# Third key tile of a masked attention: mask matmuls left out, exponentials cleared by VectorE in SBUF; ScalarE makes the high half of the split of x

## The chip, the cores and the metric

One core of a Trainium2 chip runs the whole program. The metric is the device time of one execution in microseconds (us). Engines are named as in the profile: PE (TensorE) multiplies matrices from SBUF into the eight banks of PSUM, DVE (VectorE) and ACT (ScalarE) work element by element, POOL (GpSimd) does some additions, and SP (SyncE) issues transfers. Each engine works through its own instructions in order and waits for the others by semaphores.

## The reference, cut to what matters

There are 16 batches of 512 rows by 256 features. Layer 0 is a graph convolution with a normalised adjacency matrix, layer 1 an attention with 8 heads of 32 features whose scores are masked by the same adjacency, and both have a residual and a layer norm.

```
norm_adj = adj * d[:, None] * d[None, :]                 # d = 1/sqrt(row sum)
x = layernorm(x + norm_adj @ (x @ w_gcn) + b_gcn)
q, k, v = split(x @ w_qkv)                               # 8 heads of 32
attn = softmax(where(adj == 0, -inf, q @ k.T * scale))
o = (attn @ v) @ w_proj + b_proj
x = layernorm(x + o + layernorm(o) * gamma + beta)
```

## The kernel before

**Two passes over the scores.** Every batch has 32 score tiles of 128 rows by 512 columns (8 heads, 4 tiles each). In the first pass `score` (L462) makes a tile with the queries on the partitions, in one of two PSUM banks; DVE's `mask_and_max` (L805) adds the mask, takes each row's minimum of the negated scores and leaves the result in `neg_s`; ACT's `exp_row` (L607) takes the exponential in place and its row sum. From these come the softmax's constants, which DVE's `c_column` and `c_row_copy` (L795) and a small transpose on PE (`transpose_c`, L470) turn into two more rows of `q_stack`. In the second pass `score_t` makes the scores again, keys on the partitions: a matmul of `negmask_t` by an identity (L482) puts the mask into a bank, and a second one (L486) adds keys times queries and the constants. ACT's `exp_t` (L599) writes the exponential, by now the final weight, into `pt`. PE's `weigh` (L499) multiplies it by `v`. A unit of the second pass is two heads of one key tile m; a batch has 16 units, four in each of four key tiles m over both groups g of four heads, and `score_t` and `exp_t` do one unit in a slot. Three PSUM banks serve the second pass, so the second half of a unit needs the bank whose exponential was the first half of the unit before it.

**The loop.** A step takes one batch forward at every stage, so that step i works on five batches at once: the graph convolution of batch i+2, its layer norm and q, k, v of batch i+1, first-pass scores of batch i, second pass of batch i-1 and the rest of it, projection and last layer norms of batch i-2. A step has 16 slots, s = 0 to 15, and the order inside a slot is written out by hand in the `step` function of every engine. In slot s PE does one unit of `score_t`, then two score tiles, numbers 2s and 2s+1, then a block of 12 or 6 matmuls of other stages; in slots 1, 5, 9 and 13 also two calls of `weigh`. DVE does some remainders first, then `mask_and_max` of tiles 2s and 2s+1, then statistics and norms. ACT does `exp_row` of tile 2s-2, some copies, `exp_row` of tile 2s-1, then `exp_t`.

**Who waits for whom.** With two banks for the first pass, PE may make tiles 2s+2 and 2s+3 only after DVE has done tiles 2s and 2s+1. DVE's tile k needs `exp_row` of tile k-3, since `neg_s` has three buffers. `split_x` on DVE makes `x_hi` (L724) and `x_lo` (L726), 128 by 256, for four row tiles in slots 1, 3, 5 and 6; `aggregate` (L363) on PE needs all of them in slot 9. The other splits are shared: ACT makes the rounded high half (`z_hi`, `yt_hi`, `ot_hi` L590, `stage_hi` L578) and DVE the rest of it (`ot_lo` L752, `stage_lo` L767). The last layer norm has a chain over both engines: `ln3_stats` in slot 11 on DVE, `inverse_root` (L623, L625) in slot 12 on ACT just ahead of `exp_t`. SP loads the two halves of x in turn into the one buffer `x_raw`.

Of the kernel before, what the change touches and what calls it, by code (L numbers as in the profile page):

```python
# [5 lines left out]
def gcn_attention_resnorm_kernel(nc: bass.Bass, x, adj, w_gcn, b_gcn, w_qkv, w_proj, b_proj, ln_gamma, ln_beta, out):  # L6
# [30 lines left out]
    H = G * J  # L37
    SCALE = float(HD) ** -0.5
    EPS = 1e-5
    NEG = -1e30  # L40
    KS = 3 * HD
    KC = KS + 2
    SLOTS = 16
# [1 line left out]
    TILES = G * QUAD  # L45
    UNITS = TILES // 2
    ST_BANKS = 3
    MS_RING, PT_RING = 3, 6
    LN1_STEPS, LN2_STEPS = 12, 32
    LOADS = 3 * 16  # L50
# [9 lines left out]
    def live(b):  # L60
        return not isinstance(b, int) or 0 <= b < B

    def parity(b):
        return (b if isinstance(b, int) else b[1]) % 2
# [4 lines left out]
    def upto(per, b, k):  # L69

        return per * b + k if isinstance(b, int) else b[0] * (2 * per) + (per * b[1] + k)
# [14 lines left out]
    with ExitStack() as ctx:  # L86
# [3 lines left out]
        def sem(name):  # L90
            return ctx.enter_context(nc.semaphore(name))
# [70 lines left out]

        x_hi_set, x_split, z_lo_set, yt_lo_set, qk_lo_set, ot_lo_set = (
            sem(n) for n in ("x_hi_set", "x_split", "z_lo_set", "yt_lo_set", "qk_lo_set", "ot_lo_set"))
        row_max, c_step, c_rows_set, ln1_step, y_set, ln2_step, res_set = (
            sem(n) for n in ("row_max", "c_step", "c_rows_set", "ln1_step", "y_set", "ln2_step", "res_set"))
        yb_set, xb_set, yo_set = sem("yb_set"), sem("xb_set"), sem("yo_set")
# [40 lines left out]
        def column(k):  # L208
            g, t, j = score_tile(k)
            return g * QUAD + j * T + t  # L210
# [7 lines left out]
        def st_bank(u, n):  # L218

            turn = 2 * u + n  # L220
            return ST + turn % ST_BANKS, max(h for h in range(turn - 2 * ST_BANKS, turn)
                                             if h % (2 * UNITS) % ST_BANKS == turn % ST_BANKS)

        def unit_of_slot(i, s):

# [100 lines left out]
        def _(pe):  # L326
# [147 lines left out]
            def score_t(b, u):  # L474

                if live(b):
                    g, m, p = u // (2 * T), u // 2 % T, u % 2
                    for n in range(2):
                        h = g * J + 2 * p + n
                        bank, before = st_bank(u, n)  # L480
                        wait(pe, p_exp, upto(2 * UNITS, b, before + 1))
                        nc.tensor.matmul(ps[:, bank, :], ident_b[:, :], negmask_t[:, m, :], start=True, stop=False)  # L482
                        if u % (2 * T) == 0 and n == 0:
                            pe.wait_ge(ones_loaded, 4 * 16)
                            pe.wait_ge(c_loaded[g], upto(32, b, 32))
                        nc.tensor.matmul(ps[:, bank, :], k_stack[parity(b)][0:KC, h, m * P:(m + 1) * P],  # L486
                                         q_stack[parity(b)][0:KC, h, :], start=False, stop=True).then_inc(st_made, 1)

            def weigh(b, g, m):

                if live(b):
                    if m == 0:
                        wait(pe, ot_lo_set, upto(G, b, g))
                        pe.wait_ge(v_set, upto(2, b, 2))
                    pe.wait_ge(p_exp, upto(2 * UNITS, b, 2 * (g * 2 * T + 2 * m + 2)))
                    for j in range(J):
                        u = b * UNITS + g * 2 * T + 2 * m + j // 2
                        h = g * J + j
                        last = nc.tensor.matmul(ps[j * HD:(j + 1) * HD, AV, :], v[:, parity(b), m, h * HD:(h + 1) * HD],  # L499
                                                pt[:, u % PT_RING, j % 2, :], start=m == 0, stop=m == T - 1)  # L500
                    last.then_inc(av_made, 1)
# [40 lines left out]
        def _(act):  # L542
# [12 lines left out]
            for n, (hi, _, raw) in enumerate(weights):  # L555
                if n == 1:
                    act.wait_ge(w_loaded, 16 * 5)
                nc.scalar.activation(hi, raw, ACT.Copy).then_inc(w_hi_set, 1)

            def z_hi_part(b, c):  # L560
                if live(b):
# [74 lines left out]
            def step(i):  # L636
                first, front, last, back = minus(i, -2), minus(i, -1), minus(i, 1), minus(i, 2)
                for s in range(SLOTS):
                    exp_row(i if s else last, (2 * s - 2) % TILES)

                    if s == 0 and i != 0:
                        qk_hi(i, 1, 1)
                    if s in (1, 2):
                        v_copy(i, s - 1)
                    if s in (3, 4) and i == 0:
                        qk_hi(0, 1, s - 3)
                    if s == 5:
                        yt_hi_part(front, 0)
                        yt_hi_part(front, 1)
                    if s in (7, 8):  # L650
                        qk_hi(front, 0, s - 7)
                    if s == 13 and not filling(i):
                        qk_hi(front, 1, 0)
                    if s in (6, 14):
                        ot_round(last, (s - 6) // 8)
                    exp_row(i if s else last, (2 * s - 1) % TILES)
                    if s in (10, 12):
                        z_hi_part(first, (s - 10) // 2)
                    if s == 1:
                        inverse_root(front, 0)  # L660
                    if s == 7 and i != B:
                        inverse_root(back, 1)
                    if s == 12 and i != B:
                        inverse_root(back, 2)
                    exp_t(*unit_of_slot(i, s))
                    if s in (5, 9) and i == B:
                        inverse_root(back, s // 4)
                    if s in (8, 9) and filling(i):
                        load_third(0, 0, s - 8)
                    if s == 0:  # L670
                        ln_sum(last, 1)
                    if s == 8:
                        ln_sum(i, 0)
# [5 lines left out]
        def _(dve):  # L679
# [37 lines left out]
            def split_x(b, t):  # L717
                if live(b):
                    if t == 0:
                        wait(dve, gcn_sum, upto(2, b, 0))  # L720
                    if t % 2 == 0:
                        dve.wait_ge(*x_ready(b, t // 2))
                    raw = x_tiles(b, t // 2)[:, t % 2, :]
                    nc.vector.tensor_scalar(x_hi[:, t, :], raw, d_inv[:, t:t + 1], None, ALU.mult).then_inc(x_hi_set, 1)  # L724
                    dve.wait_ge(x_hi_set, upto(T, b, t + 1))
                    nc.vector.scalar_tensor_tensor(x_lo[:, t, :], raw, d_inv[:, t:t + 1], x_hi[:, t, :].bitcast(f32),  # L726
                                                   ALU.mult, ALU.subtract).then_inc(x_split, 1)
# [69 lines left out]
            def mask_and_max(b, k):  # L797

                if live(b):
                    g, t, j = score_tile(k)  # L800
                    made, free = ahead(dve, upto(TILES, b, k + 1)), ahead(dve, upto(TILES, b, k - MS_RING + 1))
                    dve.wait_ge(consts_made, 3)
                    dve.wait_ge(sa_made, made)
                    wait(dve, row_exp, free)
                    nc.vector.tensor_tensor_reduce(  # L805
                        out=neg_s[:, (b * TILES + k) % MS_RING, :], in0=ps[:, SA + (k if k < 4 else k + 1 if k < 20 else k + 2) % 2, :],
                        in1=negmask[:, t, :], scale=-1.0, scalar=3e38, op0=ALU.add, op1=ALU.min,
                        accum_out=neg_max[:, parity(b), column(k):column(k) + 1]).then_inc(row_max, 1)

            def tile_stats(n, chain, src, tiles):  # L810
                for t in tiles:
# [76 lines left out]
            def step(i):  # L888
                first, front, last, back = minus(i, -2), minus(i, -1), minus(i, 1), minus(i, 2)
                for s in range(SLOTS):  # L890
# [40 lines left out]
                        ln3_stats(back)  # L931
                    if s == (9 if i == B else 13):
                        ln3_finish(back)
                    if s in (1, 3, 5, 6) and not (first_step(i) and s < 5):
                        split_x(minus(i, -2), (1, 3, 5, 6).index(s))
                    if s == 6 and first_step(i):
                        make_mask_t()
                    if s == 12 and first_step(i):
# [10 lines left out]
        def _(pool):  # L949
# [37 lines left out]
            def add_beta(b, h):  # L987

                if live(b):
                    if h == 0:  # L990
                        pool.wait_ge(y_set, upto(T, b, T))
                    wait(pool, ln2_step, upto(LN2_STEPS, minus(b, 2), 16 + 4 * h))
                    pool.wait_ge(c_step, upto(3 * G, b, 3))
                    tiles = slice(2 * h, 2 * h + 2)
                    nc.gpsimd.tensor_tensor(yb[:, parity(b), tiles, :], y[:, parity(b), tiles, :],  # L995
                                            beta[:, :].unsqueeze(1).to_broadcast([P, 2, D]), ALU.add).then_inc(yb_set, 1)
# [36 lines left out]
```

## Time and profile before

| | us |
|---|---|
| median of 3 runs | 916.64 (915.9 to 916.73) |
| profiled execution | 918.33 |
| its span, first to last instruction | 916.5 |
| PE busy | 859.3 (94%) |
| DVE busy | 757.8 (83%) |
| ACT busy | 748.7 (82%) |
| one step in the steady part (12 of them) | 52.7 |

The profile is of one execution. Busy times overlap between engines. Matmuls are pipelined, so one's duration is longer than what it adds to the stream: that is the distance between two starts. The same holds on ACT and DVE, where the next instruction starts some 0.1 us before the record of the one ahead of it ends. A group of instructions has its time of start first in the timeline.

### The profile page before, as it was taken

How to read it: one execution, taken by the hardware profiler on the slowest of the kernel's cores; microseconds unless marked ns; L12 is line 12 of the kernel's file. 1: busy time of each engine (PE TensorE's matmuls, PEld its weight loads, DVE VectorE, ACT ScalarE, POOL GpSimd, SP SyncE). 2: the span in 40 equal slices, each digit the busy share in tenths (PEclk: the TensorE clock that was granted, in tenths of full speed). 3: DMA queues.
4: the chain of work that ended last, by engine and by line, in shares of the span. 5: the costliest groups of instructions: out<-in, count | busy, mean ns of one | idle time of the engine just before them, and what ended most of it. 6: DMA issues, size and time to landing. Idle time of an engine off the chain costs nothing. (4 is left out here: it accounts for less than half of the span.)

```text
span 916.5 us, 15603 instructions
## 1 busy us (share of the span) xinstructions
PE 859.3 (94%) x4684; PEld 553.2 (60%) x4684; DVE 757.8 (83%) x2384; ACT 748.7 (82%) x1875; POOL 132.1 (14%) x114
## 2 busy tenths in 40 slices
PE   5779999999999999999999999999999999979792
PEld 4657557566665766566666756666575666636341
DVE  6687867889888888998888889888888898786855
ACT  4158898889888888888888898888888898889861
POOL 4111011101111110211111011111111010111111
PEclk9989999999999999999999999999999999999997
DMA  5244132341414333141523315141332413141001
GB/s 175 60 102 116 47 97 55 77 110 48 105 48 105 82 82 94 46 125 39 122 54 82 94 50 136 47 106 48 82 93 70 116 48 93 36 123 41 25 1 46
DMA packets 49187, 71.59 MB, mean 78 GB/s; under 512 B 5328, under 2 KB 23760, under 8 KB 49104
## 3 DMA queue, kind: packets, MB, share of 16 engines
q1 hardware_dynamic: 48816, 70.08, 30.5%
q8 instruction: 38, 0.62, 0.3%
q10 hardware_dynamic: 288, 0.52, 0.3%
q14 instruction: 45, 0.37, 0.1%
HBM read 11.27 MB, written 8.39 MB: 21 GB/s over the span
## 5 line engine op out<-in xcount | busy, mean ns | idle before, releaser
L607 ACT ACTIVATE neg_s<-neg_s,neg_max 128x512 f32<-128x512 f32 x512 | 370.0, 725 | 77.2 <-DVE neg_max L805 76.6
L805 DVE CUSTOM_DVE_ANT_0 neg_s<-ps,negmask 128x512 f32<-128x512 f32 x512 | 331.6, 685 | 37.7 <-PE ps L462 15.0
L599 ACT ACTIVATE pt<-ps 128x512 f32<-128x512 f32 x512 | 274.3, 592 | 6.8 <-PE ps L486 6.6
L486 PE MATMUL ps<-q_stack,k_stack 98*128 98x512 f32 x512 | 270.7, 584 | 0.0
L482 PE MATMUL ps<-negmask_t,ident_b 128*128 128x512 bf16 x512 | 199.4, 389 | 12.6 <-ACT pt L599 12.6
L462 PE MATMUL ps<-k_stack,q_stack 96*128 96x512 f32 x512 | 172.9, 411 | 6.6 <-DVE neg_max L805 3.9
L482 PEld LDWEIGHTS ps<-negmask_t,ident_b 128*128 128x128 bf16 x512 | 49.3, 96 | 133.9 <-issue 69.9
L499 PE MATMUL ps<-pt,v 128*32 128x512 f32 x1024 | 126.2, 611 | 0.0
L462 PEld LDWEIGHTS ps<-k_stack,q_stack 96*128 96x128 f32 x512 | 97.8, 192 | 42.7 <-DVE neg_max L805 18.3
L486 PEld LDWEIGHTS ps<-q_stack,k_stack 98*128 98x128 f32 x512 | 102.6, 200 | 0.5
L607 ACT ACTIVATION_READ_ACCUMULATOR neg_s<-neg_s,neg_max 128x1 f32 x512 | 101.8, 199 | 0.0
L995 POOL TENSOR_TENSOR yb<-y,beta 128x512 f32<-128x512 f32 x32 | 41.1, 1286 | 285.2 <-DVE c_parts L786 211.8
L984 POOL TENSOR_TENSOR yb<-yb,o 128x512 f32<-128x512 f32 x30 | 38.5, 1283 | 277.5 <-DVE o L748 277.5
L767 DVE SCALAR_TENSOR_TENSOR stage_lo<-ps,stage_hi 128x512 fp32r<-128x512 f32 x64 | 44.1, 690 | 27.8 <-ACT stage_hi L578 27.8
L967 POOL TENSOR_TENSOR xb<-x_raw,bias_g 128x512 f32<-128x512 f32 x30 | 38.6, 1287 | 181.4 <-DVE y L737 141.8
L499 PEld LDWEIGHTS ps<-pt,v 128*32 128x32 f32 x1024 | 27.0, 110 | 61.9 <-issue 59.3
L363 PE MATMUL ps<-at_hi,x_hi 128*128 128x512 f32 x128 | 52.7, 412 | 4.7 <-DVE at_lo L689 2.7
L331 PE MATMUL ps<-yt_hi,wq_hi 128*128 128x512 f32 x128 | 51.7, 404 | 1.7 <-DVE yt_lo L752 1.7
L331 PE MATMUL ps<-yt_hi,wq_lo 128*128 128x512 f32 x128 | 51.4, 401 | 0.0
L331 PE MATMUL ps<-yt_lo,wq_hi 128*128 128x512 f32 x128 | 51.2, 400 | 0.0
L363 PE MATMUL ps<-at_hi,x_lo 128*128 128x512 f32 x128 | 50.8, 397 | 0.0
L363 PE MATMUL ps<-at_lo,x_hi 128*128 128x512 f32 x128 | 50.6, 395 | 0.0
(102 smaller groups left out, 1394.6 us busy)
## 6 DMA issues: line engine op xcount, KB each, us to landing
k_stack<-stage_hi SPq DMA_DIRECT2D x64, 256.0 KB, 3.6
q_stack<-stage_hi SPq DMA_DIRECT2D x63, 256.0 KB, 3.8
q_stack<-stage_lo SPq DMA_DIRECT2D x32, 256.0 KB, 3.7
k_stack<-stage_lo SPq DMA_DIRECT2D x31, 256.0 KB, 4.1
x_raw<-in_x SPq DMA_DIRECT2D x30, 256.0 KB, 3.7
out<-o SPq DMA_DIRECT2D x15, 512.0 KB, 3.3
pt<-in_adj SPq DMA_DIRECT2D x2, 512.0 KB, 4.5
q_stack<-c_rows SPq DMA_DIRECT2D x64, 8.0 KB, 1.8
```

What stands on the lines that cost most here:

```text
L331: last = nc.tensor.matmul(dst, a, b, start=n == 0, stop=n == len(terms) - 1)
L363: last = nc.tensor.matmul(ps[:, misc_bank(c), :], p, q, start=half == 0 and n == 0, stop=half == 1 and n == len(terms) - 1)
L462: nc.tensor.matmul(ps[:, SA + turn % 2, :], q_stack[parity(b)][0:KS, g * J + j, t * P:(t + 1) * P], k_stack[parity(b)][0:KS, g * J + j, :] ...
L482: nc.tensor.matmul(ps[:, bank, :], ident_b[:, :], negmask_t[:, m, :], start=True, stop=False)
L486: nc.tensor.matmul(ps[:, bank, :], k_stack[parity(b)][0:KC, h, m * P:(m + 1) * P], q_stack[parity(b)][0:KC, h, :], start=False, stop=True) ...
L499: last = nc.tensor.matmul(ps[j * HD:(j + 1) * HD, AV, :], v[:, parity(b), m, h * HD:(h + 1) * HD], pt[:, u % PT_RING, j % 2, :], start=m = ...
L599: nc.scalar.activation(pt[:, (b * UNITS + u) % PT_RING, n, :], ps[:, st_bank(u, n)[0], :], ACT.Exp).then_inc(p_exp, 1)
L607: nc.scalar.activation(neg_s[:, (b * TILES + k) % MS_RING, :], neg_s[:, (b * TILES + k) % MS_RING, :], ACT.Exp, bias=neg_max[:, parity(b), ...
L767: nc.vector.scalar_tensor_tensor(stage_lo[:, which, :], ps[:, misc_bank(2 * g + which), :], (SCALE, 1.0)[which], stage_hi[:, which, :].bit ...
L805: nc.vector.tensor_tensor_reduce(out=neg_s[:, (b * TILES + k) % MS_RING, :], in0=ps[:, SA + (k if k < 4 else k + 1 if k < 20 else k + 2) % ...
L967: nc.gpsimd.tensor_tensor(xb[:, 2 * h:2 * h + 2, :], x_tiles(b, h), bias_g[:, :].unsqueeze(1).to_broadcast([P, 2, D]), ALU.add).then_inc(x ...
L995: nc.gpsimd.tensor_tensor(yb[:, parity(b), tiles, :], y[:, parity(b), tiles, :], beta[:, :].unsqueeze(1).to_broadcast([P, 2, D]), ALU.add) ...
```

## The change

- The mask matmul is left out for the whole third key tile (m = 2): units 4, 5, 12 and 13 of every batch, which `score_t` makes in slots 0, 1, 8 and 9. Their second matmul now starts the bank (`start=True`).
- `mask_late` on DVE clears these exponentials in SBUF: one instruction of 128 by 1024 for each unit takes the smaller of `negmask_t` + 2^100 and the exponential. The mask's value is -2^100 for this, so that the sum is 0 where there is no edge and huge where there is one. It stands at the end of DVE's slots 1, 2, 9 and 10. `weigh` of m = 2 waits for it, in PE's slots 5 and 13.
- `x_hi` comes from ACT (`x_hi_part`), in its slots 0, 2, 5 and 6 ahead of `exp_t`, from batch 1 on. DVE still makes `x_lo`; its last two now stand in slots 6 and 7.
- POOL's `add_beta` waits for the masks of the batch before it.

```diff
@@
-    NEG = -1e30
+    NEG = -2.0 ** 100
+    LATE_M, LATE_P = 2, (0, 1)
@@
+        def masked_late(u):
+            return u // 2 % T == LATE_M and u % 2 in LATE_P
@@
-                        nc.tensor.matmul(ps[:, bank, :], ident_b[:, :], negmask_t[:, m, :], start=True, stop=False)
+                        if not masked_late(u):
+                            nc.tensor.matmul(ps[:, bank, :], ident_b[:, :], negmask_t[:, m, :], start=True, stop=False)
...
-                                         q_stack[parity(b)][0:KC, h, :], start=False, stop=True).then_inc(st_made, 1)
+                                         q_stack[parity(b)][0:KC, h, :], start=masked_late(u), stop=True).then_inc(st_made, 1)
@@
+                    if m == LATE_M:
+                        pe.wait_ge(p_masked, upto(G * len(LATE_P), b, (g + 1) * len(LATE_P)))
@@
+            def x_hi_part(b, t):
+                if live(b):
+                    if t == 0:
+                        wait(act, gcn_sum, upto(2, b, 0))
+                    if t % 2 == 0:
+                        act.wait_ge(*x_ready(b, t // 2))
+                    nc.scalar.activation(x_hi[:, t, :], x_tiles(b, t // 2)[:, t % 2, :], ACT.Copy,
+                                         scale=d_inv[:, t:t + 1]).then_inc(x_hi_set, 1)
@@
+                    if s in (0, 2, 5, 6) and not first_step(i):
+                        x_hi_part(first, (0, 2, 5, 6).index(s))
@@
-                    nc.vector.tensor_scalar(x_hi[:, t, :], raw, d_inv[:, t:t + 1], None, ALU.mult).then_inc(x_hi_set, 1)
+                    if b == 0:
+                        nc.vector.tensor_scalar(x_hi[:, t, :], raw, d_inv[:, t:t + 1], None, ALU.mult).then_inc(x_hi_set, 1)
@@
+            def mask_late(b, g, p):
+                if live(b):
+                    u = g * 2 * T + 2 * LATE_M + p
+                    unit = pt[:, (b * UNITS + u) % PT_RING, :, :]
+                    dve.wait_ge(consts_made, 3)
+                    dve.wait_ge(p_exp, upto(2 * UNITS, b, 2 * u + 2))
+                    nc.vector.scalar_tensor_tensor(unit, negmask_t[:, LATE_M, :].unsqueeze(1).to_broadcast([P, 2, N]), -NEG,
+                                                   unit, ALU.add, ALU.min).then_inc(p_masked, 1)
@@
-                    if s in (1, 3, 5, 6) and not (first_step(i) and s < 5):
-                        split_x(minus(i, -2), (1, 3, 5, 6).index(s))
+                    if s in (1, 3, 6, 7) and not (first_step(i) and s < 5):
+                        split_x(minus(i, -2), (1, 3, 6, 7).index(s))
+                    if s % 8 in (1, 2)[:len(LATE_P)]:
+                        mask_late(last, s // 8, s % 8 - 1)
@@
+                    wait(pool, p_masked, upto(G * len(LATE_P), b, 0))
```

On DVE, from the end of slot 1 to the first tile of slot 3, this stands before (L805 is a score tile, L795 the copy of the constants that opens slot 2, and the last four rows are the norm of y, behind which slot 3 begins):

```order
L805 ISA neg_max 128x1
L724 TENSOR_SCALAR x_hi<-x_raw,d_inv 128x256
L726 SCALAR_TENSOR_TENSOR x_lo<-x_raw,d_inv,x_hi 128x256
L795 CAST c_rows<-ps 32x128
L805 ISA neg_s,neg_max<-ps,negmask 128x512
L805 ISA neg_max 128x1
L805 ISA neg_s,neg_max<-ps,negmask 128x512
L805 ISA neg_max 128x1
L826 TENSOR_TENSOR rstd0<-root0 128x4
L828 SCALAR_TENSOR_TENSOR rstd0<-rstd0,var_eps0 128x4
L831 SCALAR_TENSOR_TENSOR rstd0<-rstd0,root0 128x4
L847 TENSOR_SCALAR y<-y,mean_var0,rstd0 128x256 x4
```

The same stretch with the change, where L839 is the new instruction, L827 the score tile, L817 the copy of the constants and L879 the norm of y:

```order
L748 SCALAR_TENSOR_TENSOR x_lo<-x_raw,d_inv,x_hi 128x256
L839 SCALAR_TENSOR_TENSOR pt<-negmask_t,pt 128x1024
L817 CAST c_rows<-ps 32x128
L827 ISA neg_s,neg_max<-ps,negmask 128x512
L827 ISA neg_max 128x1
L827 ISA neg_s,neg_max<-ps,negmask 128x512
L827 ISA neg_max 128x1
L858 TENSOR_TENSOR rstd0<-root0 128x4
L860 SCALAR_TENSOR_TENSOR rstd0<-rstd0,var_eps0 128x4
L863 SCALAR_TENSOR_TENSOR rstd0<-rstd0,root0 128x4
L879 TENSOR_SCALAR y<-y,mean_var0,rstd0 128x256 x4
L839 SCALAR_TENSOR_TENSOR pt<-negmask_t,pt 128x1024
```

One mask (slot 1) stands ahead of the copy of the constants, in the place of an `x_hi`, and one (slot 2) between the norm of y and slot 3, where nothing is taken away.

On ACT, slots 5 and 6 before: L607 is `exp_row`, L568 the high half of y transposed, L590 `ot_hi`, L599 `exp_t`.

```order
L607 ACTIVATE neg_s,sums<-neg_s,neg_max 128x512
L568 ACTIVATE yt_hi<-ps 128x512 x2
L607 ACTIVATE neg_s,sums<-neg_s,neg_max 128x512
L599 ACTIVATE pt<-ps 128x512 x2
L607 ACTIVATE neg_s,sums<-neg_s,neg_max 128x512
L590 ACTIVATE ot_hi<-ps 128x512
L607 ACTIVATE neg_s,sums<-neg_s,neg_max 128x512
L599 ACTIVATE pt<-ps 128x512 x2
```

The same slots with the change (L626 is `exp_row`, L587 the high half of y, L609 `ot_hi`, L618 `exp_t`, L576 the new `x_hi`):

```order
L626 ACTIVATE neg_s,sums<-neg_s,neg_max 128x512
L587 ACTIVATE yt_hi<-ps 128x512 x2
L626 ACTIVATE neg_s,sums<-neg_s,neg_max 128x512
L576 ACTIVATE x_hi<-x_raw,d_inv 128x256
L618 ACTIVATE pt<-ps 128x512 x2
L626 ACTIVATE neg_s,sums<-neg_s,neg_max 128x512
L609 ACTIVATE ot_hi<-ps 128x512
L626 ACTIVATE neg_s,sums<-neg_s,neg_max 128x512
L576 ACTIVATE x_hi<-x_raw,d_inv 128x256
L618 ACTIVATE pt<-ps 128x512 x2
```

Each of the two slots has one instruction more, ahead of its `exp_t`.

## Rows read from the trace of the kernel before

**Rows 1.** The page, part 1: busy time, share of span, instructions.

```profile
PE 859.3 (94%) x4684; PEld 553.2 (60%) x4684; DVE 757.8 (83%) x2384; ACT 748.7 (82%) x1875; POOL 132.1 (14%) x114
```

**Rows 2.** Stretches: length, busy time of each engine, granted clock, DMA share, GB/s.

```profile
415.50:468.10 52.60, 52.01 (x292) 33.75 (x290) 46.30 (x148) 45.94 (x116) 7.72 (x6) 1.00 0.33 82
784.30:833.70 49.40, 44.73 (x244) 26.26 (x244) 38.75 (x125) 44.36 (x112) 5.12 (x4) 1.00 0.31 76
```

**Rows 3.** Timeline of PE, one step: start, us, instruction, idle before and releaser.

```profile
411.52 0.63 PE L462 MATMUL ps<-k_stack,q_stack 96*128 96x512 f32 x2
...
416.01 0.39 PE L482 MATMUL ps<-negmask_t,ident_b 128*128 128x512 bf16 x1
...
416.48 0.64 PE L462 MATMUL ps<-k_stack,q_stack 96*128 96x512 f32 x2
...
422.17 0.64 PE L462 MATMUL ps<-k_stack,q_stack 96*128 96x512 f32 x2
...
434.09 1.02 PE L462 MATMUL ps<-k_stack,q_stack 96*128 96x512 f32 x2
...
437.25 0.63 PE L462 MATMUL ps<-k_stack,q_stack 96*128 96x512 f32 x2
...
442.18 0.63 PE L462 MATMUL ps<-k_stack,q_stack 96*128 96x512 f32 x2
...
450.37 0.39 PE L482 MATMUL ps<-negmask_t,ident_b 128*128 128x512 bf16 x1 [0.16 <-ACT pt L599]
...
464.21 0.63 PE L462 MATMUL ps<-k_stack,q_stack 96*128 96x512 f32 x2
```

**Rows 4.** Timeline of DVE, the same step.

```profile
415.77 0.28 DVE L795 CAST c_rows<-ps 32x128 fp32r<-32x128 f32 x1 [1.16 <-PE ps L470]
417.01 0.69 DVE L805 CUSTOM_DVE_ANT_0 neg_s<-ps,negmask 128x512 f32<-128x512 f32 x1 [0.96 <-ACT neg_s L607]
...
420.73 0.68 DVE L805 CUSTOM_DVE_ANT_0 neg_s<-ps,negmask 128x512 f32<-128x512 f32 x1
...
421.95 0.38 DVE L724 TENSOR_SCALAR x_hi<-x_raw,d_inv 128x256 fp32r<-128x256 f32 x1
422.37 0.48 DVE L726 SCALAR_TENSOR_TENSOR x_lo<-x_raw,d_inv,x_hi 128x256 fp32r<-128x256 f32 x1
...
433.25 0.68 DVE L805 CUSTOM_DVE_ANT_0 neg_s<-ps,negmask 128x512 f32<-128x512 f32 x1
...
435.98 0.68 DVE L805 CUSTOM_DVE_ANT_0 neg_s<-ps,negmask 128x512 f32<-128x512 f32 x1
...
442.71 0.69 DVE L805 CUSTOM_DVE_ANT_0 neg_s<-ps,negmask 128x512 f32<-128x512 f32 x1 [0.97 <-PE ps L462]
...
462.15 0.68 DVE L805 CUSTOM_DVE_ANT_0 neg_s<-ps,negmask 128x512 f32<-128x512 f32 x1
```

**Rows 5.** Timeline of ACT, the same step.

```profile
424.09 0.72 ACT L607 ACTIVATE neg_s<-neg_s,neg_max 128x512 f32<-128x512 f32 x1 [0.16 <-DVE neg_max L805]
...
433.98 0.72 ACT L607 ACTIVATE neg_s<-neg_s,neg_max 128x512 f32<-128x512 f32 x1 [0.37 <-DVE neg_max L805]
434.60 0.19 ACT L607 ACTIVATION_READ_ACCUMULATOR neg_s<-neg_s,neg_max 128x1 f32 x1
434.70 0.57 ACT L578 ACTIVATE stage_hi<-ps 128x512 fp32r<-128x512 f32 x1
435.17 0.71 ACT L607 ACTIVATE neg_s<-neg_s,neg_max 128x512 f32<-128x512 f32 x1
...
449.39 0.20 ACT L623 ACTIVATE root<-var_eps 128x4 f32<-128x4 f32 x1 [0.55 <-DVE var_eps L821]
```

**Rows 6.** Groups by line and form: count, busy us, mean ns, idle before.

```profile
L767 DVE SCALAR_TENSOR_TENSOR stage_lo<-ps,stage_hi 128x512 fp32r<-128x512 f32 x64 | 44.1, 690 | 27.8 <-ACT stage_hi L578 27.8
L700 DVE TENSOR_SCALAR negmask_t<-ps 128x2048 bf16<-128x2048 f32 x1 | 2.3, 2276 | 0.0
L694 DVE TENSOR_SCALAR negmask<-pt 128x2048 bf16<-128x2048 f32 x1 | 1.2, 1215 | 0.0
```

More of the change, by code:

```diff
@@ L164, in gcn_attention_resnorm_kernel @@
             sem(n) for n in ("x_hi_set", "x_split", "z_lo_set", "yt_lo_set", "qk_lo_set", "ot_lo_set"))
+        p_masked = sem("p_masked")
         row_max, c_step, c_rows_set, ln1_step, y_set, ln2_step, res_set = (
```

## The prediction

> **What bounds the kernel now.** I read the busy times first: PE is busy for 94% of the span, DVE and ACT for 83% and 82% [rows 1]. In the steady part a step takes 52.7 us, from 411.52 to 464.21 for the same pair of score tiles [rows 3], and in it PE is busy for 52.0, DVE for 46.3 and ACT for 45.9 us, the clock fully granted [rows 2]. By that view PE is the bound and the others have 6 us to spare. The timelines say something narrower. I write S(s) for the start of PE's two score tiles of slot s, and M(s) for the start of DVE's work on them. PE may make those of slot s+1 only when DVE has finished both of slot s. At slot 8 this wait is seen: DVE starts at 433.25, PE's pair starts at 434.09 and takes 1.02 us where it takes 0.64 elsewhere [rows 3, 4]. So its second tile starts at 434.70, and the pair counts as if it had begun undisturbed at 434.47: S(8) = M(7) + 1.22. The next one, S(9) = 437.25, stands 1.27 behind M(8) = 435.98 [rows 3, 4]: PE has 0.05 us to spare there. And S(4) = 422.17 is 1.44 behind M(3) = 420.73, 0.22 to spare. PE is full, but DVE runs right at its heels from slot 2 to slot 9. Only where PE has a long slot (1, 9) does DVE wait: 1.16 us ahead of the copy of the constants and 0.96 ahead of tile 4, and 0.97 ahead of tile 20 [rows 4]. There M is reset to S + 0.53 (416.48 and 417.01; 442.18 and 442.71).
>
> **What the change takes from PE.** A mask matmul and its partner take 0.47 us (416.01 to 416.48) [rows 3], so one is worth 0.23. Eight a step are 1.84 us, 0.46 in each of slots 0, 1, 8 and 9. Over 16 batches that is 29 us if PE alone counted.
>
> **What it gives DVE.** No row shows the new instruction. A two-operand one of 512 columns takes 690 ns, and the mask made from PSUM takes 2276 for 2048 columns: 1.03 ns a column, so 1024 columns last 1.22 us [rows 6], and some 0.09 less counts in the stream, since the next one starts that much earlier: **1.13 us**, four times a step. From below: 2048 columns of a one-operand form from SBUF took 1215 ns, about twice as fast [rows 6]; at that speed the mask would count 0.6. From above: 1.22, nothing overlapped, and up to 1.3 more where one of POOL's instructions (six in 7.72 us [rows 2]) were in the way. I take 1.13, as the other two-operand rows are of the slow kind. Out go four `x_hi`, 0.42 us each (421.95 to 422.37) [rows 4]. DVE's busy time grows from 46.3 by about 3 to some 49.4 us.
>
> **What it gives ACT.** `x_hi` there is 256 columns from SBUF with a scale from memory. `exp_row`, 512 columns with a bias from memory, holds the engine for 0.62 us before its accumulator is read (433.98 to 434.60), and a plain copy of 512 columns for 0.47 (434.70 to 435.17) [rows 5]. The first less half of the second gives 0.39; bounds 0.24 and 0.62. I take **0.40**, 1.6 us a step.
>
> **Slots 2 to 9**, counted from S(2) = 416.48. Before: M(2) = 0.53, M(3) = 4.25, S(4) = 5.69, M(8) = 19.50, S(9) = 20.77 [rows 3, 4].
> - Slot 1's mask costs nothing: it falls into the 1.16 us in which DVE waits for the constants, and takes the place of an `x_hi`.
> - Slot 2's mask has no cover. DVE works without a pause from M(2) to M(3), so M(3) = 5.38, and S(4) = 5.38 + 1.22 = 6.60 instead of 5.69: PE stalls 0.9 us.
> - An `x_hi` less in slot 3: M(4) comes 1.13 - 0.42 = 0.71 later than before. With it comes ACT, whose `exp_row` at 424.09 waited for this M(4) with 0.16 idle, and then had no pause until the wait of 0.37 at 433.98 [rows 5]. Into this stretch of ten us fall two `x_hi`, in slots 5 and 6, 0.80 us; 0.37 of it is covered by that pause. Behind it stand `exp_row`, `stage_hi`, DVE's `stage_lo` and M(8). So M(8) is later by 0.71 for the late start and 0.43 for the `x_hi`, less 0.10 that DVE's own chain had added: about 20.54, and S(9) = 21.76. DVE alone would bring M(8) at 19.45: it loses 0.42 + 0.80 + 0.38 us in slots 3, 5 and 6 and gets 0.42 + 1.13, and would leave S(9) where it was.
> - The 0.46 us that PE saves in each of slots 8 and 9 is spent in the wait for DVE. **S(2) to S(9): 21.76 instead of 20.77.**
>
> **Slots 9 to 1.** S(9) to S(10) stays 4.93: a long slot of PE, in whose shadow (the pause ahead of 442.71) the third mask falls. The fourth, at the end of slot 10, has no cover. M(11) is 1.13 later. The norm's chain follows: ACT waited 0.55 for it at 449.39, the exponential behind it let PE go on at 450.37 after a wait of 0.16 [rows 3, 5], so PE's slot 13 comes 1.13 later too, and DVE's slots 12 to 15 with it. At the end of the chain M(0) = 462.15 had 0.84 to spare against S(1) = 464.21 (462.15 + 1.22 = 463.37) [rows 3, 4]. PE's savings of slots 0 and 1, 0.92 us, meet a chain that is 1.13 later with 0.84 to spare. **S(10) to S(1): 22.32 instead of 22.03.** S(1) to S(2) stays 4.96, as DVE's slot 1, mask and all, is over before the constants are needed.
>
> Sum: 21.76 + 4.93 + 22.32 + 4.96 = 53.97 us a step instead of 52.7, **1.26 more**. There are 12 steps of this kind: 15.1 us. The first with a second pass has no projection, o or last norm, so DVE has room and PE gains: -1.5, of at most 1.84. In the last three PE has no graph convolution (busy 44.7 of 49.4 in the first) [rows 2]; no `x_hi` is left to take from DVE, ACT waits for DVE's norms: estimate +2, between 0 and +4. Together **+15.6**. The profiled execution took 918.33 us, 1.83 more than its span: 933.9. It lies 1.69 above the median of the runs, so the median should be **932.2 us**.
>
> **POOL and the queues.** `add_beta` now starts behind slot 10's mask instead of slot 9's constants, some 7 us later. Its result is wanted four slots on, in slot 14, and it takes 1.3 us twice [rows 2]: nothing. `weigh` waits in slot 5 for masks made in slot 2, and in 13 for slot 10: nothing. ACT's third `x_hi` needs the second half of x, whose load starts after `x_lo` in slot 3 and was there in time for DVE's slot 5: if it comes later than ACT's slot 5, `exp_t` and all behind it wait; I see 0.7 us of room. On SP nothing is moved.
>
> **The rivals.**
> - *PE is the bound, and the others fit in* (11%). 1.84 us a step in 14 steps: 26 less, about 891. For it: 46.3 + 3 of DVE is still below 50.9. Against it: the room lies in slots 1 and 9, and two of four masks stand elsewhere. [...]
> - *The mask runs at double speed* (7%): 0.6 instead of 1.13. Then M(3) is 0.6 late and M(11) 0.6, S(9) comes at about 21.2, the second half gains 0.24: 52.9 a step at ACT's price, and 51.8 if ACT's stretch gives way too; 905 to 919. The Trainium skill's page "VectorE: DVE Perf Modes", section "The perf-mode tier table", has two-operand work in fp32 at single speed, which would speak against this rival.
> - *ACT's stretch gives way* (14%): its `x_hi` are cheaper (0.24) or its chain has slack I can't see. DVE alone sets S(9) at 20.7, and the step takes 52.9: +0.2 a step, with the ends 917 to 921.
> - *More late than this* (12%): an `x_hi` of 0.6, one mask meeting POOL (1.3 us each), or a half of x that comes too late for ACT: +0.3 to +0.7 a step more, 936 to 942. That `weigh` waits for a mask, so that the matmul is only traded for a wait, would belong here; it needs a mask three slots late.
> - *As forecast* (56%): 926 to 937.
>
> **The numbers.** About 0.2% (1.8 us) is what a measurement of this kernel can tell from no change. Faster: the first rival and 5 of the second's 7%, together 16%. Within 0.2%: the other 2 and half of the third, 9%. Slower: the rest, 75%. The range 914 to 940 leaves out PE's gain (11), most of the double speed (5) and the far end of the late cases (4), 20% together. The likeliest case's own range is 926 to 937.
>
> **What would show it.** The steady step at 54.0 us; the new instruction at 1.22 us; a pair of score tiles in slot 4 that takes longer than 0.64, with PE waiting for `neg_max`, and again at slots 8, 9 and 12; PE's mask time down by a quarter and its idle time up by some 3 us a step; ACT without its pause in slots 5 to 8; DVE busy for 49 of 54 us. I am wrong if the step is 52.7 or less: then either the mask is short, or DVE and ACT make up after slot 4 what they lose there.

## The result and the profile after

The changed kernel takes **951.43 us** (median of 6 runs, 947.18 to 952.82) against 916.75 of the kernel before in the same comparison: 1.0367 times as long, 95% interval 1.0343 to 1.0391. I had forecast 932.2, range 914 to 940. The direction was right, the size was less than half of what came (15.6 of 34.7 us), and the time lies outside the range.

The page of the changed kernel, parts 1 and 2 (busy time; the span in 40 slices, granted clock in tenths); the first row answers to [rows 1]:

```profile
PE 867.5 (91%) x4493; PEld 550.3 (58%) x4556; DVE 807.5 (85%) x2388; ACT 770.1 (81%) x1935; POOL 131.3 (14%) x114
...
PEclk8999999999999999999999999999999999988785
```

PE is busy for longer than before (867.5 against 859.3 us) although the program has 128 matmuls fewer: a pair of score tiles whose second one waits counts as busy all the while, and so does a matmul at half the clock. For the same reason PE's idle time in the 12 steady steps grew by only 1.4 us a step (from 0.6 to 2.0), where I had put some 3. The clock row falls at its end, where before it was 9 but for one 8 near the start and a 7 in the last slice.

To see where the time is, I cut each trace at the transpose of the constants in slot 1 of every step (the matmul `ps<-ident,c_parts`). The span grew from 916.5 to 948.3:

| stretch | before | changed | difference | forecast |
|---|---|---|---|---|
| start to slot 1 of step 2 | 151.9 | 151.4 | -0.5 | -1.5 |
| 12 steady steps | 632.4 (52.7 each) | 650.3 (54.2 each) | +17.9 | +15.1 |
| step 14 | 49.4 | 52.3 | +2.9 | |
| step 15 | 45.1 | 49.3 | +4.2 | |
| from there to the end | 37.7 | 45.1 | +7.4 | +2 for these three |

**The steady step came nearly as the walk had it** (54.2; forecast 53.97). PE in slots 0 and 1 and then in the step from 423.37 on, the changed kernel's timeline (start, us, instruction, idle before and releaser), answering to [rows 3]:

```profile
415.35 0.63 PE L493 MATMUL ps<-q_stack,k_stack 98*128 98x512 f32 x2
...
417.72 0.85 PE L493 MATMUL ps<-q_stack,k_stack 98*128 98x512 f32 x2
...
423.37 0.69 PE L468 MATMUL ps<-k_stack,q_stack 96*128 96x512 f32 x2
...
429.50 1.11 PE L468 MATMUL ps<-k_stack,q_stack 96*128 96x512 f32 x2 [0.24 <-DVE neg_max L827]
...
442.05 0.84 PE L468 MATMUL ps<-k_stack,q_stack 96*128 96x512 f32 x2
...
444.93 0.91 PE L468 MATMUL ps<-k_stack,q_stack 96*128 96x512 f32 x2
...
450.17 0.64 PE L468 MATMUL ps<-k_stack,q_stack 96*128 96x512 f32 x2
...
456.00 1.11 PE L468 MATMUL ps<-k_stack,q_stack 96*128 96x512 f32 x2
...
472.63 0.63 PE L468 MATMUL ps<-k_stack,q_stack 96*128 96x512 f32 x2
```

The pairs of slots 4, 8, 9 and 12 (429.50, 442.05, 444.93 and 456.00) take 0.84 to 1.11 us instead of 0.64 (slot 8's took 1.02 before as well): the second tile waits for DVE, as was forecast for these four. S(10) is 26.80 behind S(2), forecast 26.69; S(1) is 22.46 behind S(10), forecast 22.32. DVE in the same step, answering to [rows 4]:

```profile
427.02 1.22 DVE L839 SCALAR_TENSOR_TENSOR pt<-negmask_t,pt 128x1024 f32<-128x1024 bf16 x1
428.16 0.68 DVE L770 TENSOR_TENSOR o<-ps,bias_p 128x512 f32<-128x512 f32 x1
428.76 0.68 DVE L827 CUSTOM_DVE_ANT_0 neg_s<-ps,negmask 128x512 f32<-128x512 f32 x1
...
443.98 0.68 DVE L827 CUSTOM_DVE_ANT_0 neg_s<-ps,negmask 128x512 f32<-128x512 f32 x1
...
455.25 0.68 DVE L827 CUSTOM_DVE_ANT_0 neg_s<-ps,negmask 128x512 f32<-128x512 f32 x1
```

The clearing lasts 1.22 us and the next instruction starts 1.14 after it. M(3) is 428.76 - 423.37 = 5.39 (forecast 5.38), M(8) 20.61 (forecast 20.54), M(11) follows S(10) by 5.08 (forecast 5.08). On ACT, answering to [rows 5], `x_hi` counts for 0.40 us (434.22 to 434.62), the forecast to the hundredth, and there is no pause from 429.47 to slot 9:

```profile
429.47 0.72 ACT L626 ACTIVATE neg_s<-neg_s,neg_max 128x512 f32<-128x512 f32 x1 [1.88 <-DVE neg_max L827]
...
434.22 0.51 ACT L576 ACTIVATE x_hi<-x_raw,d_inv 128x256 fp32r<-128x256 f32 x1
434.62 1.08 ACT L618 ACTIVATE pt<-ps 128x512 f32<-128x512 f32 x2
```

**The ends did not.** The last three stretches lost 14.5 us where I had put 2. Of the kernel before, by half steps where they matter (columns as in [rows 2]; the last but one is the share of DMA, the one ahead of it the granted clock):

```profile
833.70:855.00 21.30, 19.09 (x107) 10.47 (x106) 16.50 (x54) 20.15 (x52) 3.20 (x3) 1.00 0.01 2
855.00:878.80 23.80, 18.96 (x77) 6.97 (x77) 14.86 (x51) 18.85 (x48) 1.93 (x2) 0.86 0.07 24
878.80:916.50 37.70, 21.28 (x141) 11.49 (x137) 23.38 (x79) 12.97 (x30) 5.12 (x4) 0.86 0.09 29
```

And of the changed one, from step 14 on:

```profile
801.70:827.50 25.80, 23.63 (x122) 13.68 (x122) 22.38 (x69) 22.66 (x58) 2.55 (x2) 0.93 0.13 32
827.50:853.90 26.40, 24.44 (x115) 13.87 (x114) 21.16 (x62) 22.06 (x55) 2.51 (x2) 0.87 0.44 111
853.90:877.40 23.50, 20.70 (x101) 10.72 (x102) 19.07 (x57) 21.51 (x55) 2.57 (x2) 0.86 0.00 1
877.40:903.20 25.80, 20.31 (x76) 7.55 (x73) 16.74 (x51) 17.64 (x44) 2.50 (x2) 0.76 0.07 23
903.20:948.30 45.10, 25.59 (x135) 13.96 (x133) 26.77 (x82) 13.04 (x30) 5.11 (x4) 0.73 0.07 24
```

The clock, 1.00 before until the second half of step 15, is down in every one of these. Three cuts of 4 us show two falls in the changed kernel's step 14. PE is busy for only 2.28 of 4.00 us (it waits for ACT), then full and at 0.67. From 828 to 832 the clock is at 1.00 again, and at 836 PE is full at 0.50, which is 1.2 instead of 2.4 GHz:

```profile
820.00:824.00 4.00, 2.28 (x6) 1.21 (x7) 3.28 (x13) 4.00 (x11) 0.00 (x0) 0.91 0.82 195
824.00:828.00 4.00, 4.00 (x20) 1.12 (x20) 3.93 (x12) 3.34 (x9) 0.00 (x0) 0.67 0.03 6
...
836.00:840.00 4.00, 4.00 (x11) 2.19 (x9) 2.19 (x7) 3.69 (x11) 0.00 (x0) 0.50 0.00 0
```

And in the last step there is a wait that the steady steps don't have, first as PE and then as DVE shows it:

```profile
923.45 3.64 PE L508 MATMUL ps<-pt,v 128*32 128x512 f32 x16 [3.10 <-DVE pt L839]
```

```profile
919.65 1.38 DVE L917 TENSOR_SCALAR o<-o,mean_var,rstd 128x256 f32<-128x256 f32 x4
920.95 2.35 DVE L839 SCALAR_TENSOR_TENSOR pt<-negmask_t,pt 128x1024 f32<-128x1024 bf16 x2
```

The last two clearings stand behind the whole last norm of batch 14 (L917) in DVE's order. With no score tiles of a next batch PE and ACT are through with the exponentials long before, and `weigh` waits 3.10 us for them. After it, it takes 3.64 us where it took 1.92 before: half the clock.

### The profile page after: what moved, and what is told of

Read it like the earlier page. It is cut to its first block and busy times, and to the rows that moved or that the text cites. A ratio compares the mean times of both kernels' runs of the same rounds, so it can differ in the third digit from the quotient of the medians.

```text
span 948.3 us, 15489 instructions
## 1 busy us (share of the span) xinstructions
PE 867.5 (91%) x4493; PEld 550.3 (58%) x4556; DVE 807.5 (85%) x2388; ACT 770.1 (81%) x1935; POOL 131.3 (14%) x114
## 5 line engine op out<-in xcount | busy, mean ns | idle before, releaser
L626 ACT ACTIVATE neg_s<-neg_s,neg_max 128x512 f32<-128x512 f32 x512 | 370.4, 726 | 91.9 <-DVE neg_max L827 91.9
L827 DVE CUSTOM_DVE_ANT_0 neg_s<-ps,negmask 128x512 f32<-128x512 f32 x512 | 331.5, 684 | 30.3 <-issue 24.9
L618 ACT ACTIVATE pt<-ps 128x512 f32<-128x512 f32 x512 | 274.9, 594 | 9.5 <-PE ps L493 9.5
L493 PE MATMUL ps<-q_stack,k_stack 98*128 98x512 f32 x512 | 259.5, 552 | 13.1 <-ACT pt L618 12.2
L468 PE MATMUL ps<-k_stack,q_stack 96*128 96x512 f32 x512 | 185.9, 426 | 15.7 <-DVE neg_max L827 10.4
L489 PE MATMUL ps<-negmask_t,ident_b 128*128 128x512 bf16 x321 | 126.9, 395 | 13.1 <-ACT pt L618 13.1
L508 PE MATMUL ps<-pt,v 128*32 128x512 f32 x1024 | 130.4, 629 | 3.1 <-DVE pt L839 3.1
L626 ACT ACTIVATION_READ_ACCUMULATOR neg_s<-neg_s,neg_max 128x1 f32 x512 | 102.8, 201 | 0.0
L489 PEld LDWEIGHTS ps<-negmask_t,ident_b 128*128 128x128 bf16 x384 | 37.4, 97 | 106.7 <-issue 63.2
L839 DVE SCALAR_TENSOR_TENSOR pt<-negmask_t,pt 128x1024 f32<-128x1024 bf16 x64 | 77.9, 1218 | 0.0
L789 DVE SCALAR_TENSOR_TENSOR stage_lo<-ps,stage_hi 128x512 fp32r<-128x512 f32 x64 | 44.2, 690 | 24.6 <-ACT stage_hi L597 24.1
L369 PE MATMUL ps<-at_hi,x_lo 128*128 128x512 f32 x128 | 51.5, 402 | 0.0
L369 PE MATMUL ps<-at_lo,x_hi 128*128 128x512 f32 x128 | 51.4, 402 | 0.0
```

The lines of the kernel that those rows point to most:

```text
L369: last = nc.tensor.matmul(ps[:, misc_bank(c), :], p, q, start=half == 0 and n == 0, stop=half == 1 and n == len(terms) - 1)
L468: nc.tensor.matmul(ps[:, SA + turn % 2, :], q_stack[parity(b)][0:KS, g * J + j, t * P:(t + 1) * P], k_stack[parity(b)][0:KS, g * J + j, :] ...
L618: nc.scalar.activation(pt[:, (b * UNITS + u) % PT_RING, n, :], ps[:, st_bank(u, n)[0], :], ACT.Exp).then_inc(p_exp, 1)
L626: nc.scalar.activation(neg_s[:, (b * TILES + k) % MS_RING, :], neg_s[:, (b * TILES + k) % MS_RING, :], ACT.Exp, bias=neg_max[:, parity(b), ...
L789: nc.vector.scalar_tensor_tensor(stage_lo[:, which, :], ps[:, misc_bank(2 * g + which), :], (SCALE, 1.0)[which], stage_hi[:, which, :].bit ...
L827: nc.vector.tensor_tensor_reduce(out=neg_s[:, (b * TILES + k) % MS_RING, :], in0=ps[:, SA + (k if k < 4 else k + 1 if k < 20 else k + 2) % ...
```

## The experiments

Two theories had to be told apart for the steady step. **The walk over the slots**: a mask on DVE costs by where it stands, nothing in slots 1 and 9, and PE's saving counts only where DVE is not at its heels. **Busy times**: what counts is how much each engine has to do. For the ends the question was whether clearing, the move of `x_hi` or the clock costs the time. All steps are cut as above; the kernel before is timed beside each group, and ratios are to it.

### The clearing left out

```diff
-                    if s % 8 in (1, 2)[:len(LATE_P)]:
-                        mask_late(last, s // 8, s % 8 - 1)
-                    if m == LATE_M:
-                        pe.wait_ge(p_masked, upto(G * len(LATE_P), b, (g + 1) * len(LATE_P)))
-                    wait(pool, p_masked, upto(G * len(LATE_P), b, 0))
```

> The changed kernel with the clearing on DVE left out, and the two waits for it: the third key tile's weights are then not masked, so a part of the computation is missing. PE keeps its saving of 1.84 us a step and ACT makes x_hi. Theory (DVE's uncovered masks hold PE up): steady step 51.7 us (PE's slot 4 runs undisturbed; slots 5 to 8 stay bound by ACT and DVE, S(2) to S(9) 20.6; slots 10 to 1 21.2), total about 903. Rival (PE's work alone counts once the masks are gone): step 50.9, total about 890. Rival (the loss came from x_hi on ACT, not from the masks): step over 53.5, total over 935.

Measured: 911.48 us, ratio 0.9926 (0.9906 to 0.9946), step 51.92. So the whole loss hangs on the clearing. But even with it free, the step is a full microsecond above the 50.9 that PE's work alone would give: the walk said 51.7. The total was forecast 8 us too low: 2.7 of it are in the steady steps; the last three stretches took 2.8 us more than in the kernel before, with the clock at 0.87 for two half steps, and the part ahead of step 2 took 0.6 more.

### Only the move of x_hi

```diff
-    LATE_M, LATE_P = 2, (0, 1)
+    LATE_M, LATE_P = 2, ()
```

(no unit is masked late any more, so every mask matmul stays; the clearing and its waits are left out as above)

> The kernel before, with x_hi on ACT and x_lo in slots 1, 3, 6, 7, nothing else (all mask matmuls stay). Theory: DVE gains 0.42 in slot 3, ACT's full stretch gets 0.8 more with 0.37 of it covered: step 52.6 us against 52.7, total 914 to 917. Rival (ACT's stretch is what makes the changed kernel slow): step 53.1 or more, total over 922.

Measured: 918.70 us, ratio 1.0016 (1.0003 to 1.0030), step 52.63. The 1.6 us a step that DVE is rid of are worth 0.07. The total came out above the 914 to 917 that I had put, 2 us over the kernel before: in the profile step 1 takes 51.4 instead of 50.6 us, and the last three stretches are unchanged (132.3 against 132.2). The Trainium skill ("Perfetto Trace Analysis", Optimizing Scalar/DVE Operations) says that if DVE is saturated, giving some of its work to ScalarE may make sense. DVE was not saturated here (46.3 of 52.6 us), ACT was as full (45.9), and the trace shows next to nothing coming of the move.

### Only the clearing

```diff
-                    if s in (0, 2, 5, 6) and not first_step(i):
-                        x_hi_part(first, (0, 2, 5, 6).index(s))
@@
-                    if b == 0:
-                        nc.vector.tensor_scalar(x_hi[:, t, :], raw, d_inv[:, t:t + 1], None, ALU.mult).then_inc(x_hi_set, 1)
+                    nc.vector.tensor_scalar(x_hi[:, t, :], raw, d_inv[:, t:t + 1], None, ALU.mult).then_inc(x_hi_set, 1)
@@
-                    if s in (1, 3, 6, 7) and not (first_step(i) and s < 5):
-                        split_x(minus(i, -2), (1, 3, 6, 7).index(s))
+                    if s in (1, 3, 5, 6) and not (first_step(i) and s < 5):
+                        split_x(minus(i, -2), (1, 3, 5, 6).index(s))
```

> The changed kernel with x_hi back on DVE, in slots 1, 3, 5 and 6 as before: the masks alone. Theory: M(3) 1.13 later and nothing taken from DVE or added to ACT on the way to slot 8, S(9) at 21.9 behind S(2), second half 22.3: step 54.1 to 54.3, total 948 to 953, as the changed kernel. Rival (moving x_hi saved DVE time that counted): step 55 or more, total over 960. Rival (x_hi on ACT costs): step under 53.7, total under 945.

Measured: 944.03 us, ratio 1.0291 (1.0262 to 1.0320), step 54.12. DVE's steady steps are now fuller than the changed kernel's, and the step is not longer. The step is the theory's, but the total lies 4 us under it and just inside the range that I had given the rival in which `x_hi` on ACT costs (under 945). The ends lose 9.3 us instead of 14.5. From slot 1 of step 14 on the two kernels run the same instructions in the same order on every engine, as no `x_hi` is left there, and still these stretches differ by 5.2 us. In the tail, the largest of the three differences (41.5 against 45.1), the clock is at 0.83 where the changed kernel has 0.73:

```profile
900.50:942.00 41.50, 21.96 (x135) 11.92 (x133) 26.77 (x82) 13.05 (x30) 5.11 (x4) 0.83 0.08 26
```

So what the clock takes is not fixed by the instructions of a stretch alone. What in the steps ahead makes the difference is not shown.

### Only the covered masks

```diff
-    LATE_M, LATE_P = 2, (0, 1)
+    LATE_M, LATE_P = 2, (0,)
```

(with `x_hi` on DVE as in the run before)

> Only the units whose clearing falls into DVE's slots 1 and 9 are cleared late (units 4 and 12), x_hi on DVE as before; the other two of the third key tile keep their mask matmul. Theory: both masks lie in DVE's waits ahead of the constants and cost nothing, PE saves 0.46 in slots 0 and 8; the one in slot 8 is eaten by the wait for DVE, the one in slot 0 counts: step 52.24 us, total 909 to 912, 0.6% faster than before. Rival (a mask costs wherever it stands, by DVE's busy time): half of the changed kernel's loss, step 53.4, total about 934.

Measured: 915.77 us, ratio 0.9987 (0.9975 to 0.9999), step **52.24**, the forecast to the hundredth. DVE shows why the mask is free: it ends just as the constants are ready, and the waits of 1.16 and 0.96 us of [rows 4] are what it took the place of:

```profile
413.04 1.22 DVE L836 SCALAR_TENSOR_TENSOR pt<-negmask_t,pt 128x1024 f32<-128x1024 bf16 x1
414.17 0.27 DVE L814 CAST c_rows<-ps 32x128 fp32r<-32x128 f32 x1
414.69 0.69 DVE L824 CUSTOM_DVE_ANT_0 neg_s<-ps,negmask 128x512 f32<-128x512 f32 x1 [0.24 <-issue]
```

But of the 5.6 us won in twelve steps 4.2 are gone behind them: step 14 takes 51.5 us instead of 49.4 and the tail 39.6 instead of 37.7. This is where my forecast for this run (909 to 912) failed too. The run with covered masks and filler below separates the two: with the filler step 14 is at 49.3 again, so that its loss was the clock's, and the tail stays at 39.7, where `weigh` waits 1.9 us for the one late mask.

### One uncovered mask at a time

```diff
-            return u // 2 % T == LATE_M and u % 2 in LATE_P
+            return u == 5
...
-                    if s % 8 in (1, 2)[:len(LATE_P)]:
-                        mask_late(last, s // 8, s % 8 - 1)
+                    if s == 2:
+                        mask_late(last, 0, 1)
```

(the other with `u == 13`, `s == 10` and `mask_late(last, 1, 1)`; the waits of `weigh` and POOL follow; `x_hi` on DVE)

> One unit a batch is cleared late: unit 5, at the end of DVE's slot 2; x_hi on DVE as before; PE saves 0.46 us, in its slot 1. Theory by the walk over the slots: M(3), S(4) and S(9) come 1.1 later, S(9) at 21.85 behind S(2); the second half gains the 0.46 (21.57): step 53.3 us against 52.7. Rival (PE's saving and DVE's busy time just add up, -0.46 and a share of 1.13): under 52.9.

> One unit a batch is cleared late: unit 13, at the end of DVE's slot 10; PE saves 0.46 us, in its slot 9. Theory by the walk: the saving is lost in slot 9's wait for DVE, M(11) and with it the norm's chain and PE's slot 13 come 1.13 later: step 53.8 us, so that this one mask costs more than slot 2's. Rival (the two cost the same, since each is one uncovered instruction): 53.3.

Measured, in two runs of each: 932.51 us and step 53.38 for slot 2, 934.40 and 53.81 for slot 10; ratios 1.0166 (1.0127 to 1.0206) and 1.0187 (1.0145 to 1.0229). The two totals don't differ beyond their intervals, but the steps do, in every one of the twelve, and they are the walk's. Slot 2's mask holds up slot 4, which is the first of these rows (from the kernel with slot 2's), and slot 10's holds up slot 12 and what follows (from the other):

```profile
427.32 1.11 PE L468 MATMUL ps<-k_stack,q_stack 96*128 96x512 f32 x2 [0.28 <-DVE neg_max L824]
```

```profile
451.71 1.11 PE L468 MATMUL ps<-k_stack,q_stack 96*128 96x512 f32 x2
```

The differences also add: 0.68 (slot 2) + 1.11 (slot 10) - 0.46 (the covered two) make 1.33, against 1.42 with all four.

### The last three batches by matmul

```diff
+        def late_batch(b):
+            return 0 <= b < 13
...
-                        if not masked_late(u):
+                        if not masked_late(b, u):
...
+                if live(b) and late_batch(b):        # in mask_late; the counts of p_masked follow
```

> The changed kernel, but batches 13, 14 and 15 (whose second pass runs in the last three steps) keep their mask matmuls and are not cleared by DVE. Theory (the 14 us lost behind step 13 come from the clearing, by way of DVE's time, a late mask at the end and PE's clock): steps 14 and 15 and the tail are 49.4, 45.1 and 37.7 us again, the steady step stays 54.2, total 935 to 938 against 951.4. Rival (they come from x_hi on ACT or from the order of the steps ahead): total over 944.

Measured: 938.34 us, ratio 1.0230 (1.0213 to 1.0247); steady step 54.2, step 14 at 49.4, step 15 at 43.9, the tail 37.7. Without clearing in these steps the whole loss of the ends is gone, and the clock is at 1.00 again until the second half of step 15. Step 14:

```profile
805.10:829.00 23.90, 22.19 (x126) 13.65 (x124) 20.32 (x65) 21.92 (x56) 3.11 (x3) 1.00 0.15 35
829.00:854.40 25.40, 22.45 (x117) 12.56 (x118) 18.43 (x61) 22.44 (x57) 2.01 (x2) 1.00 0.47 116
```

### The changed kernel with a filler for PE

```diff
+            def fill(i, s):
+                ...                                   # count and PSUM bank by step and slot, and a wait until the bank is free
+                for _ in range(count):
+                    nc.tensor.matmul(ps[:, MISC + bank, :], wq_hi[:, 0, 0:P], wq_hi[:, 0, 0:N], start=True, stop=True)
```

> The changed kernel with matmuls that nobody reads where PE has pauses at the ends: six in slots 2 and 3 of step 1, four in slots 8 to 11, 13 and 14 of step 14, four in slots 6 to 15 of step 15. Theory (part of the loss at the ends is TensorE's clock, which falls after PE's pauses): granted clock 1.00 in steps 1, 14 and 15; step 14 at 50.5 us instead of 52.3, step 15 at 46.5 instead of 49.3, the tail about as it was; total 944 to 947. Rival (the ends are slow because DVE is, and the lower clock is only a sign of it): clock up, times of the steps as before or longer by the added matmuls, total 950 to 955.

Measured: 942.33 us, ratio 1.0277 (1.0260 to 1.0293), 9 us less than the changed kernel, and below my estimate. Step 14 took 51.5, step 15 44.7 and the tail 40.8 us (52.3, 49.3 and 45.1 without). From the second half of step 14 on:

```profile
827.70:853.60 25.90, 25.02 (x130) 15.11 (x129) 21.34 (x64) 22.06 (x57) 2.52 (x2) 1.00 0.45 113
853.60:875.80 22.20, 21.81 (x120) 13.34 (x120) 18.45 (x57) 21.01 (x54) 2.57 (x2) 1.00 0.01 2
875.80:898.40 22.60, 19.96 (x99) 10.84 (x98) 17.19 (x52) 18.16 (x46) 2.52 (x2) 1.00 0.08 25
898.40:939.20 40.80, 21.20 (x137) 11.55 (x133) 26.80 (x82) 12.92 (x30) 5.12 (x4) 0.88 0.08 27
```

PE does more and is done sooner. The filler only puts matmuls where PE had paused, and the clock stays at 1.00 in steps 14 and 15. The tail has no filler, begins at the full clock, and loses 3.1 us to before instead of 7.4: that rest is the wait for the late mask, which is still there, while `weigh` behind it is back at 1.92:

```profile
917.69 1.92 PE L508 MATMUL ps<-pt,v 128*32 128x512 f32 x16 [3.12 <-DVE pt L856]
```

Step 1 did not gain (51.6 with and without), though the clock of its first half rose from 0.93 to 1.00. That DVE sets the pace there is argued; with the covered masks alone the same filler took 0.9 us off step 1 (51.1 to 50.2).

### Three faster versions, and the kernel before with the filler

> The kernel of e4 (only units 4 and 12 cleared late, x_hi on DVE) with the same filler. Theory (clock): step 1 at 50.2, step 14 at 49.4 us instead of 51.5, steady step 52.24, total 911 to 913, 0.5% faster than before. Rival (DVE's time at the ends): 915 to 918.

> The kernel of e4, but only batches 1 to 12 are cleared late, whose second pass runs in the steady steps 2 to 13; the others keep their mask matmuls. Theory: steady step 52.24, steps 1, 14, 15 and the tail as before the change, total 910 to 912, 0.6% faster. Rival (the gain of the steady steps is given back behind them whatever the last batches do): 915 to 917.

> The kernel of e9 (units 4 and 12 of batches 1 to 12 cleared late) with four matmuls that nobody reads in each of PE's slots 6 to 15 of step 15. Theory: the clock, 0.86 in the second half of step 15, is 1.00; step 15 at 44.2 us instead of 45.2: total 911 to 912, 0.1% below e9. Rival (no clock effect beyond the noise): as e9, 912.7.

> The kernel before with the same filler in step 15 and nothing else. Theory: step 15 at 44.2 us instead of 45.1, everything else the same, total 1 us below before. Rival: the added matmuls cost what they gain, no difference.

| kernel | median us | ratio to before (95%) | step | steps 14, 15, tail |
|---|---|---|---|---|
| covered masks and filler | 912.63 | 0.9948 (0.9931 to 0.9964) | 52.24 | 49.3, 44.2, 39.7 |
| covered masks, batches 1 to 12 | 912.71 | 0.9946 (0.9931 to 0.9961) | 52.24 | 49.4, 45.2, 37.7 |
| the same and filler in step 15 | **911.12** | 0.9941 (0.9917 to 0.9966) | 52.24 | 49.4, 43.8, 37.7 |
| before and filler in step 15 | 916.68 | 0.9990 (0.9973 to 1.0007) | 52.70 | 49.4, 43.8, 37.7 |

The edit of the best is `LATE_P = (0,)`, `late_batch` with 1 <= b < 13, `x_hi` on DVE, and the filler. It is 0.6% faster than before; the kernel before with the filler is not told from the one without. The second row came 0.7 us above its estimate. In the second and third rows the last of the twelve steps takes 52.7 us and the other eleven 52.24. That the filler adds something of its own is seen in the trace only (step 15 is 1.3 us shorter with it, in both pairs); in the totals the intervals overlap.

## Why the prediction was wrong

- **What bounds the kernel: right.** The rule S(s+1) = M(s) + 1.22 and the reset behind slots 1 and 9 gave the steady step of seven kernels: 51.7, 52.6, 54.1 to 54.3, 52.24, 53.3, 53.8 and (with the forecast) 53.97, measured 51.92, 52.63, 54.12, 52.24, 53.38, 53.81 and 54.20.
- **Prices: right.** Clearing 1.13, measured 1.14; `x_hi` 0.40, measured 0.40; a mask matmul 0.23, by the covered masks of slot 0 (0.46 for two) as forecast.
- **Steady part: 15.1 forecast, 17.9 measured.** The sum's parts give 1.28 us a step and not 1.26, which is 0.2 in all. Of the rest half is in slots 2 to 10 (0.11 us a step), half in slots 10 to 1 (0.14). The second is probably ACT's `x_hi` in slot 0, which my walk did not price at all: the pair of `score_t` matmuls of slot 1 takes 0.85 us where slot 0's takes 0.63 (rows at 417.72 and 415.35 above). With `x_hi` on DVE the pair of slot 1 takes 0.63 and the step is 0.08 shorter; but no run moved this one instruction alone:

```profile
417.18 0.63 PE L493 MATMUL ps<-q_stack,k_stack 98*128 98x512 f32 x2
```

- **The last three steps: wrong, and this is the step that failed.** "estimate +2, between 0 and +4" measured +14.5. I had the right place and no walk for it. Two mechanisms were missing. First, PE's clock: I read it as fully granted in the steady part and left it out of the sum, though the trace of the kernel before has it at 0.86 in the second half of step 15 and in the tail. Clearing makes PE wait longer in steps that have no graph convolution to fill it, and the clock falls. By the filler this is 0.8 + 4.6 + 4.3 = 9.7 us of the 14.5; the filler alone takes 1.3 off step 15 before, so some 8 belong to the change. This share is that of one kernel: with the same last instructions and `x_hi` on DVE until then, the ends lost 5.2 us less. Second, the mask that comes late: I had dismissed it ("it needs a mask three slots late") from the steady order, and in the last step, where nothing paces DVE against PE, it cost 3.1 (1.9 with one mask for the last batch's second group instead of two). The rest, some 3 us, is in steps 14 and 15; that it is DVE's time for the masks is argued, not shown.
- **First steps: -1.5 forecast, -0.5 measured.** Slot 2's mask holds step 1 up too: it takes 51.6 us instead of 50.6, 52.7 with slot 2's mask alone, and 50.6 with slot 10's alone. Here runs are less sure, as the start alone came between 98.6 and 102.3 us in the profiled executions.
- **Rivals.** That PE is the bound fell with the first run: even without clearing its gain does not arrive whole. Double speed fell with the row of 1.22 us. That ACT's stretch gives way, with a step of 52.9, fell with the step of 54.2 and the 0.40 us of `x_hi`. "More late than this" (12%, 936 to 942) lay nearest and named the wait of `weigh` for a mask, but its price was for more waits in the steady step, not at the ends, and it too fell short of 951.4.
- **The range** was built from the steady step's unknowns, which were small. The unknown that mattered was the sum's vaguest term.

## What to carry to other kernels

Before an instruction is added to an engine that has idle time, find where that idle time lies: here two of four equal instructions cost nothing in the steady part, where the step came out 0.46 us shorter with them, and the other two, with the matmuls they replace counted in, made it 0.68 and 1.11 us longer. Walk the fill and the drain of a pipeline with the same care as its steady part, above all where an order of work that is written out by hand loses the work that paced it. And where TensorE already waits, each further pause may also take its clock.

## What the runs showed of the hardware that I had not expected

In the changed kernel's step 14 the granted clock was at 0.67 right behind 4 us in which PE had been busy for 2.28, with no wait longer than 1.5 us, and at 0.50 in a later stretch in which PE was full (4.00 of 4.00 us). `weigh` took 3.64 us at that level and 1.92 at the full one. Two kernels with the same instructions in their last three stretches took 141.4 and 146.7 us for them, at different clocks (0.83 and 0.73 in the tail). Matmuls whose result nobody reads bought back 9 us of a kernel of 951 us.
